# Neighbour sums on VectorE in layers 0 to 2, and a paired TensorE sum in layer 3

## What was changed

In layers 0 to 2 VectorE multiplies all rows of a tile in one instruction and then adds them pairwise, halving their number until one is left, which goes to SBUF (`half`); TensorE makes no sums there. Layer 0 no longer scores one tile ahead. In layer 3 VectorE multiplies all rows in two pieces, and TensorE adds two rows in one product of 512 columns into two halves of a PSUM bank, which VectorE adds to x one after the other; ScalarE's multiplies are gone.

```diff
-    def total_y(self, n):
-        return self.bank(2 + n % 2, 0, D)
+    def total_y(self, L, n):
+        return self.half[:, n % 2, :] if L.n < 3 else self.bank(2 + n % 2)
...
-    def act_spare(self, e, n):
-
-        L = LAYERS[3]
-        g, p = self.rows(L, n), self.few[:, n % 2]
-        e.wait_ge(self.spare_ok, n + 1)
-        for k in range(SPARED):
-            for h in range(4):
-                v = g[:, k, D + 64 * h:D + 64 * h + 64]
-                m = e.activation(v, v, ACT.Copy, scale=p[:, k, h:h + 1])
-        m.then_inc(self.spared)
...
-            if l > 1 or n == 0 or n >= AHEAD:
-                self.act_exp(e, L, n)
-            if l == 1 and n + 1 < AHEAD:
-                self.act_exp(e, L, n + 1)
+            if n and l == 1:
+                self.act_below(e, n - 1)
+            self.act_exp(e, L, n)
             if l == 4:
                 if n + 2 < T:
                     self.act_asked(e, n + 2)
-                if n:
-                    self.act_spare(e, n - 1)
                 continue
-            if n and l == 1:
-                self.act_below(e, n - 1)
...
-        if L.n == 3:
-            a = SPARED
-            e.tensor_tensor(self.few[:, j], p[:, 0:a], wide(total, 1, a), ALU.mult).then_inc(self.spare_ok)
-            e.tensor_tensor(p[:, a:], p[:, a:], wide(total, 1, k + 1 - a), ALU.mult).then_inc(self.normal)
-        elif L.n != 1:
+        if L.n != 1:
...
-    def pieces(self, L, n):
-
-        a, b = SPARED if L.n == 3 else 0, KS[L.order[n]] + 1
-        c = a + DIRECT if self.halved(L, n) else (a + b + 1) // 2
-        return [(a, c), (c, b)] if c < b else [(a, b)]
-
-    def halved(self, L, n):
-
-        return KS[L.order[n]] + 1 - (SPARED if L.n == 3 else 0) > DIRECT + 2
-
-    def partial(self, n):
-        return self.half[:, n % 2, :]
-
-    def vec_weigh(self, e, L, n):
-
-        H, v0 = L.heads, D if L.n == 3 else 0
-        p, parts = self.scores(L, n)[1], self.pieces(L, n)
+    def pieces(self, n):
+
+        b = KS[MIXED[n]] + 1
+        c = (b + 2) // 4 * 2
+        return [(0, c), (c, b)]
+
+    def vec_sum(self, e, L, n):
+
+        vs, g, p = self.vs, self.rows(L, n)[:, :, 0:D], self.scores(L, n)[1]
+        c = KS[L.order[n]] + 1
         if L.n == 1:
             e.wait_ge(self.p_ok, T + n + 1)
         else:
             e.wait_ge(self.normal, self.normals(L, n))
+        v = g.rearrange("p k (h d) -> p k h d", h=L.heads)
+        e.tensor_tensor(v, v, wide(p, 3, L.hd), ALU.mult).then_inc(self.v)
+        while c > 2:
+            e.wait_ge(self.v, vs.up())
+            h = c // 2
+            e.tensor_tensor(g[:, 0:h, :], g[:, 0:h, :], g[:, c - h:c, :], ALU.add).then_inc(self.v)
+            c -= h
+        e.wait_ge(self.v, vs.up())
+        e.tensor_tensor(self.half[:, n % 2, :], g[:, 0, :], g[:, 1, :], ALU.add).then_inc(self.agg)
+
+    def vec_weigh(self, e, n):
+
+        L = LAYERS[3]
+        p, parts = self.scores(L, n)[1], self.pieces(n)
+        e.wait_ge(self.normal, self.normals(L, n))
         for a, b in parts:
-            g = self.rows(L, n)[:, a:b, v0:v0 + D].rearrange("p k (h d) -> p k h d", h=H)
-            if (a, b) == parts[-1] and self.halved(L, n):
-                e.tensor_tensor(g, g, wide(p[:, a:b], 3, L.hd), ALU.mult).then_inc(self.v)
-                e.wait_ge(self.v, self.vs.up())
-                e.tensor_reduce(self.partial(n), self.rows(L, n)[:, a:b, v0:v0 + D].rearrange("p k d -> p d k"), AX,
-                                ALU.add).then_inc(self.weighed)
-            else:
-                e.tensor_tensor(g, g, wide(p[:, a:b], 3, L.hd), ALU.mult).then_inc(self.weighed, 2 // len(parts))
+            g = self.rows(L, n)[:, a:b, D:2 * D].rearrange("p k (h d) -> p k h d", h=4)
+            e.tensor_tensor(g, g, wide(p[:, a:b], 3, L.hd), ALU.mult).then_inc(self.weighed, 2 // len(parts))
...
             e.scalar_tensor_tensor(x, y, self.total[:, n % 2, 0:1], x, ALU.mult, ALU.add).then_inc(self.x_new)
+        elif L.n == 2:
+            e.tensor_tensor(x, x, y, ALU.add).then_inc(self.x_new)
         else:
-            e.tensor_tensor(x, x, y, ALU.add).then_inc(self.x_new)
+            e.tensor_tensor(x, x, y[:, 0:D], ALU.add).then_inc(self.v)
+            e.wait_ge(self.v, vs.up())
+            e.tensor_tensor(x, x, y[:, D:2 * D], ALU.add).then_inc(self.x_new)
...
         for n in range(T):
-            if L.n or n == 0 or n >= AHEAD:
-                self.vec_scores(e, L, n)
-            if L.n == 0 and (n == 0 or n >= AHEAD):
+            self.vec_scores(e, L, n)
+            if L.n == 0:
                 self.vec_places(e, n)
-            if L.n == 0 and n + 1 < AHEAD:
-                self.vec_scores(e, L, n + 1)
-                self.vec_places(e, n + 1)
             if L.n == 1:
                 self.vec_mutual(e, n)
-            if n and (L.n or n >= AHEAD):
+            if n:
                 self.vec_finish(e, L, n - 1)
                 self.vec_stats(e, l, n - 1)
             self.vec_normal(e, L, n)
-            self.vec_weigh(e, L, n)
-            if n and L.n == 0 and n < AHEAD:
-                self.vec_finish(e, L, n - 1)
-                self.vec_stats(e, l, n - 1)
+            self.vec_sum(e, L, n)
...
-    def pe_sum(self, e, L, n):
-
-        g, y, g0 = self.rows(L, n), self.total_y(n), T * L.n + n
-        v0, b = D if L.n == 3 else 0, KS[L.order[n]] + 1
-        parts = self.pieces(L, n)
-        if g0 > 1:
-            e.wait_ge(self.x_new, g0 - 1)
+    def pe_sum(self, e, n):
+
+        L = LAYERS[3]
+        g, y, b, parts = self.rows(L, n), self.total_y(L, n), KS[L.order[n]] + 1, self.pieces(n)
+        two = y.rearrange("p (k d) -> p k d", k=2)
+        e.wait_ge(self.x_new, 3 * T + n - 1)
         for i, (a, c) in enumerate(parts):
-            e.wait_ge(self.weighed, 2 * g0 + (i + 1) * (2 // len(parts)))
-            whole = i == 1 and self.halved(L, n)
-            for k in range(a, a + 1 if whole else c):
-                v = self.partial(n) if whole else g[:, k, v0:v0 + D]
-                x = e.matmul(y, self.ident[:], v, start=(k == parts[0][0]), stop=((whole or k == b - 1) and L.n < 3))
-            if i == 0 and n and L.n in (1, 2):
-                self.pe_hidden(e, L.n + 1, n - 1)
-        if L.n == 3:
-            e.wait_ge(self.spared, n + 1)
-            for k in range(SPARED):
-                x = e.matmul(y, self.ident[:], g[:, k, v0:v0 + D], start=False, stop=(k == SPARED - 1))
+            e.wait_ge(self.weighed, 2 * n + (i + 1) * (2 // len(parts)))
+            for k in range(a, c, 2):
+                o, v = (two, g[:, k:k + 2, D:2 * D]) if k + 1 < c else (y[:, 0:D], g[:, k, D:2 * D])
+                x = e.matmul(o, self.ident[:], v, start=(k == 0), stop=(k + 2 >= b))
         x.then_inc(self.agg)
 
     def pe_layer(self, e, L):
@@ -1611,14 +1576,11 @@
                      stop=True).then_inc(self.met_sum)
             e.wait_ge(self.sym_ok, 1)
         for n in range(T):
-            self.pe_sum(e, L, n)
-            if n and l == 1:
-                self.pe_hidden(e, l, n - 1)
-            if n and l < 4:
-                self.pe_project(e, l, n - 1)
-        if l < 4:
-            self.pe_hidden(e, l, T - 1)
-            self.pe_project(e, l, T - 1)
+            if l < 4:
+                self.pe_hidden(e, l, n)
+                self.pe_project(e, l, n)
+            else:
+                self.pe_sum(e, n)
 
 
 def program(nc, x, adj, W0, a0, W1, a1, weights, biases, phis, Wq, bq, Wk, bk, Wv, bv, out):
```

More of the change, by code:

```diff
@@ L28 @@
 FLOATS = 30088
-SPARED = 3
 LAST = 14
-AHEAD = 28
-DIRECT = 7
 LATE = 4
@@ L494, in __init__ @@
         self.scored, self.p_ok, self.normal = sem("scored"), sem("p"), sem("normal")
-        self.weighed, self.spared, self.agg = sem("weighed"), sem("spared"), sem("agg")
+        self.weighed, self.agg = sem("weighed"), sem("agg")
         self.asked, self.sorted = sem("asked"), sem("sorted")
-        self.spare_ok = sem("spare_ok")
         self.a = sem("a")
@@ L539, in __init__ @@
             self.half = s2("half", [P, 2, D])
-            self.em, self.few = s2("em", [P, 2, D]), s2("few", [P, 2, SPARED, 4])
+            self.em = s2("em", [P, 2, D])
             self.sc = s2("sc", [P, 2, 4 * SLOTS])
@@ L947, in act_below @@
         e.wait_ge(self.agg, n + 1)
-        e.activation(em, self.total_y(n), ACT.Relu, scale=-1.0).then_inc(self.ex_in)
+        e.activation(em, self.total_y(LAYERS[0], n), ACT.Relu, scale=-1.0).then_inc(self.ex_in)
         e.wait_ge(self.ex_in, n + 1)
@@ L1003, in act_layer @@
             self.act_row(e, l, T - 1)
-        else:
-            self.act_spare(e, T - 1)
     def vec_weights(self, e, L):
@@ L1397, in vec_weigh @@
             e.wait_ge(self.normal, self.normals(L, n))
-        for a, b in parts:
-            g = self.rows(L, n)[:, a:b, v0:v0 + D].rearrange("p k (h d) -> p k h d", h=H)
-            if (a, b) == parts[-1] and self.halved(L, n):
```

(17 more changed lines are left out.)

## What the kernel has to compute

```python
h = jnp.maximum(_layernorm(x, axis=-1), 0.0)
x = x + _L0_gnn_ref(h, adj, ...)     # 4 heads, ends in elu
h = jnp.maximum(_layernorm(x, axis=-1), 0.0)
x = x + _L1_gnn_ref(h, adj, ...)     # 1 head: h + att @ node
h = jnp.maximum(_layernorm(x, axis=-1), 0.0)
x = x + _L2_gnn_ref(adj, h, ...)     # 4 heads
h = jnp.maximum(_layernorm(x, axis=-1), 0.0)
x = x + _L3_gnn_ref(h, adj, Wq, bq, Wk, bk, Wv, bv)   # 4 heads, q.k scores
# layer 0, and in kind the others:
alpha = jax.nn.softmax(e, axis=1)                     # e = -inf where adj == 0
out = jnp.einsum('ijh,jhd->ihd', alpha, Wh)
```

## Where the time went without the edit

| | before |
|---|---|
| median of 3 runs | 1787.46 us |
| profiled execution | 1789.32 us, span 1787.5 us |
| GpSimd (POOL) busy | 1113.7 us (62%) |
| VectorE (DVE) busy | 1115.8 us (62%) |
| TensorE (PE) busy | 998.0 us (56%) |
| ScalarE (ACT) busy | 635.3 us (36%) |
| gathers, L750 | 1104, 948 ns each; idle before them 419.9 us, of which "issue" 343.2 us in 1091 times |
| products with the identity, L1597 | 1746 records, 561.7 us |
| chain that ended last | POOL 49%, issue 18%, PE 11%, DVE 8%, ACT 7%, DMA 5% |

### Profiler output for the unedited kernel

How to read it: one execution, slowest core, us unless ns; L and a number is a source line. 1 busy time by engine, 2 the same in 40 slices (tenths; PEclk the granted TensorE clock), 3 DMA queues, 4 the chain that set the end, 5 groups by cost and what they waited for, 6 DMA issues and landing times.

```text
span 1787.5 us, 15694 instructions
## 1 busy us (share of the span) xinstructions
PE 998.0 (56%) x4123; PEld 697.5 (39%) x4124; DVE 1115.8 (62%) x2523; ACT 635.3 (36%) x2069; POOL 1113.7 (62%) x1201
## 2 busy tenths in 40 slices
PE   2666510465676633767677158788884515345455
PEld 1443300344455422545555135455542403234243
DVE  1887660978766636965456188554531929568674
ACT  5787600133334420222233124334442314243343
POOL 1000067777777567777777777777745474777774
PEclk9997555668788865888899579889987767677686
DMA  9999689455555445555455555555647485777773
GB/s 353 384 384 379 207 235 227 119 129 132 131 133 141 114 125 119 137 136 136 134 147 141 135 132 166 149 158 165 174 136 214 141 235 154 224 238 226 239 230 98
DMA packets 171223, 328.81 MB, mean 184 GB/s; under 512 B 39919, under 2 KB 82936, under 8 KB 171129
## 3 DMA queue, kind: packets, MB, share of 16 engines
q0 software_dynamic: 65920, 197.88, 41.3%
q1 hardware_dynamic: 82600, 104.48, 17.7%
q10 hardware_dynamic: 22608, 25.40, 4.2%
HBM read 288.94 MB, written 38.72 MB: 183 GB/s over the span
## 4 chain that ended last, share of the span: by engine, by line
POOL 49%; issue 18%; PE 11%; DVE 8%; ACT 7%; DMA 5%; SPq 1%; ACTq 1%; POOLq 0%; DVEq 0%
POOL s_ring L750 46%; PE ps L1597 5%; ACT s_a L805 3%; DMA s_adj<-in_adj_dram 2%; DMA s_ring<-s_tab,s_idx 2%; PE ps L1571 2%; PE ps L1540 2%; POOL s_pay L737 2%; POOL out_dram L757 1%; DVE s_sc L1290 1%; DVE s_ring L1288 1%; DVE s_ring L1406 1%; PE ps L1576 1%; SPq L600 1%; PE ps L1551 1%
## 5 line engine op out<-in xcount | busy, mean ns | idle before, releaser
L750 POOL DMA_INDIRECT s_ring<-s_tab,s_idx x1104 | 1046.3, 948 | 419.9 <-issue 343.2
L1597 PE MATMUL ps<-s_ring,s_ident 128*128 128x256 f32 x1746 | 561.7, 486 | 529.8 <-DVE s_ring L1406 529.8
L1597 PEld LDWEIGHTS ps<-s_ring,s_ident 128*128 128x128 f32 x1746 | 419.9, 249 | 648.4 <-issue 495.4
L940 ACT ACTIVATE ps<-s_sc,s_least 128x9 f32<-128x9 f32 (+12 forms) x416 | 110.5, 266 | 504.7 <-DVE s_least L1276 268.7
L1406 DVE TENSOR_TENSOR s_ring<-s_ring,ps 128x1792 f32<-128x1792 f32 (+5 forms) x208 | 257.7, 1271 | 4.5
L1272 DVE SCALAR_TENSOR_TENSOR s_sc<-s_ring 128x36 f32<-128x36 f32 (+20 forms) x96 | 18.3, 190 | 251.0 <-DMA s_ring<-s_tab,s_idx 250.7
L737 POOL DMA_INDIRECT s_pay<-s_pay_t,s_rank_i x32 | 31.2, 974 | 222.6 <-DVE s_rank_f L1148 213.1
L1288 DVE TENSOR_TENSOR s_ring<-s_ring,ps 128x2304 f32<-128x2304 f32 (+12 forms) x32 | 87.1, 2721 | 115.4 <-DMA s_ring<-s_tab,s_idx 115.0
L805 ACT ACTIVATE s_a<-s_adj 128x4096 fp8e4<-128x4096 int32 x32 | 115.4, 3610 | 14.3 <-DMA s_adj<-in_adj_dram 14.3
L1403 DVE TENSOR_REDUCE s_half<-s_ring 128x256 f32<-128x768 f32 (+7 forms) x47 | 118.0, 2511 | 1.6
L905 ACT ACTIVATE s_hT<-ps 128x256 f32<-128x256 f32 x96 | 36.9, 384 | 211.2 <-PE ps L1551 210.3
(11 more groups left out here) (186 smaller groups left out, 1235.7 us busy)
## 6 DMA issues: line engine op xcount, KB each, us to landing
s_adj<-in_adj_dram SPq DMA_DIRECT2D x32, 2048.0 KB, 16.3
s_ring<-s_tab,s_idx POOLq DMA_INDIRECT x1104, 3.1
s_tab<-s_tb ACTq DMA_DIRECT2D x32, 256.0 KB, 2.5
s_ring<-s_tab SPq DMA_DIRECT2D x32, 256.0 KB, 3.6
s_ring<-s_pay SPq DMA_DIRECT2D x32, 132.0 KB, 2.4
s_tab<-s_tb ACTq DMA_DIRECT2D x32, 132.0 KB, 2.2
s_ring<-s_tab SPq DMA_DIRECT2D x32, 132.0 KB, 2.3
s_tab<-s_tb ACTq DMA_DIRECT2D x32, 129.0 KB, 2.5
```

The source lines that it names most:

```text
L750: e.indirect_dma_start(g[:, k, 0:L.row], None, table, bass.IndirectOffsetOnAxis(ap=self.idx[:, t, k:k + 1], axis=0)).then_inc(self.gat[n % ...
L940: m = e.activation(p[:, :, h], s[:, :, h], ACT.Exp, bias=self.least[:, j, h:h + 1], scale=-1.0, accum_out=self.total[:, j, h:h + 1])
L1597: x = e.matmul(y, self.ident[:], v, start=(k == parts[0][0]), stop=((whole or k == b - 1) and L.n < 3))
```

## Expected

The prediction took GpSimd's gathers to bound the kernel. A gain of 14 us in layer 2, less 4 in layer 1 and 3 in layer 3, gave about 7 us: 1780 us, between 1758 and 1812.

## Measured

The kernel now needs 4.2% more time.

The changed kernel takes 1860.49 us (median of 10 runs, 1857.81 to 1863.2), the kernel before 1786.35 us beside it: a ratio of 1.0415 with a 95% interval of 1.0395 to 1.0436, 74 us more. The profiled execution has a span of 1858.5 us, 71.0 us over the 1787.5 us of before; its granted TensorE clock has a mean of 0.617, where it was 0.774.

A forecast was written before the change was run, and what follows sets the result against it.

The forecast's parts named there:

- GpSimd bounds the kernel: All four layers: GpSimd issues 1104 gathers, each 948 ns plus a gap of about 0.31 us, some 1390 us.
- VectorE matters only where GpSimd waits: All layers: VectorE and TensorE cost time only in GpSimd's few waits, so the change wins at most about 70 us.
- An add costs 1.03 ns per element and 0.16 us per instruction: VectorE's tree of adds: 2.3 us for eight rows, 3.0 us for ten, which drops a reduce of 1.03 us.
- Layer 2 gains about 14 us: Layer 2's loop falls from 8.90 to 7.6 us per tile, taking about 14 us over the last dozen tiles.
- the wait for the last tables: End of layer 2: GpSimd's wait of 25.2 us for tables, of which about 14 us would go.
- Layers 0 and 1: Tiles under nine rows take VectorE 0.5 to 3 us longer than their gathers; layer 0 no gain, layer 1 about 4 lost.
- Layer 3 loses about 3 us: Layer 3: half the product instructions, no small ScalarE multiplies, more VectorE work (0.8 and 0.4 us); about 3 us lost.
- the waits at the ring: Layer 3: GpSimd still waits at the ring, where 34.4 us went on the last product of a sum.
- The rival: VectorE behind in layer 0 costs 16 us, colder TensorE in layer 3 some 10: near 1806 us; slower had chance 0.30.

## Looking back

### Why the prediction was wrong

The forecast was 1780 us, between 1758 and 1812; the kernel took 1860.5 us. The main cause of the 74 us more than before is that VectorE's adds, which read both inputs from SBUF, hold back GpSimd's gathers. With the adds kept in number and length but their second input taken from PSUM (so that the sums leave the other rows out), the kernel took 1793.0 instead of 1860.5 us, and a gather 948 instead of 1013 ns. In the other direction, the kernel before took 1876.5 instead of 1786.3 us when only the weights of its multiplies were read from SBUF instead of PSUM. The Trainium skill, "SBUF — State Buffer", section "Who interferes with whom", says that a VectorE instruction with two SBUF inputs contends with a GpSimd instruction that reads SBUF, and that one with at most one SBUF input, outside the 2-port modes (`tensor_tensor` has none), does not contend with GpSimd. Both experiments agree, with 1013 and 1038 ns against 948. The same section infers that `tensor_tensor`, the instruction of these adds, leaves the generation of DMA descriptors alone. Here the indirect DMAs that GpSimd issues did wait for it; whether in reading their indices from SBUF or in making descriptors, no run here separates.

Point by point:

- **GpSimd bounds the kernel, 948 ns and a gap of 0.31 us per gather; VectorE matters only where GpSimd waits.** The first half held. The second is the step that failed: the 948 ns were taken as fixed, whatever VectorE does beside them. The gathers grew by 71.8 us in total, in layers 0 to 2 alone, and no wait in the list of waits shows that, because a held gather is counted as busy.
- **An add costs 1.03 ns per element and 0.16 us per instruction, by the 428 ns of an operation with both inputs in SBUF.** That was right for VectorE: 512 elements took 692 ns, and 687 with one input in PSUM. But this row tells only what VectorE pays. What to look at was the length of the gathers beside such operations. In the kernel before these were too few to move the mean, but its trace already held the effect: its longest gather began during an operation of VectorE with two inputs in SBUF, and ended 0.82 us after it.

```profile
1000.73 0.95 DVE L1017 TENSOR_TENSOR s_bx<-s_bx,s_bs 1x768 f32<-1x768 f32 x1
...
1001.12 1.38 POOL L750 DMA_INDIRECT s_ring<-s_tab,s_idx  x1 [0.30 <-issue]
```

- **Layer 2 gains about 14 us, its loop falling from 8.90 to 7.6 us per tile without TensorE's sums.** The mechanism was right, the size of one term was not: the loop's projection was left at its 1.72 us. With the sums gone, TensorE's granted clock fell to 0.68 of full speed at the end of layer 2, from 0.93, between its levels of 1.2 and 2.4 GHz; the projection took 3.78 us and the loop 10.2. The wait for the last tables grew from 25.2 to 38.6 us instead of shrinking. With three more products per tile to keep TensorE busy, the projection took 1.98 us and the loop 7.9, close to the estimate, and the kernel became 29.6 us faster. With the PSUM input as well, the wait for the last tables was 14.5 us, 10.7 less than before, where about 14 had been forecast.
- **Layers 0 and 1: VectorE falls behind the gathers, no gain in the one, 4 us lost in the other.** Not so. With the second input in PSUM, and the same VectorE work, the two layers took 350.1 and 345.8 us, against 356.8 and 352.7 before: 6.7 and 6.9 us gained.
- **Layer 3 loses about 3 us.** From the first gather behind its last tables to the end it went from 415.4 to 417.1 us, 1.7 lost; the waits at the ring stayed (34.4 and 35.7 us). What the paired products did by themselves was not tested; the whole layer moved by no more than that.
- **The rival, VectorE behind in layer 0 and a colder TensorE in layer 3, near 1806 us.** Neither happened where it was put: layer 0 was shorter than before once the gathers were not held, and in layer 3 the granted clock went only from 0.71 to 0.70. The colder TensorE did come, in layers 0 to 2, and counted at the end of layer 2.

Taken together: the changed kernel without both costs, with the second input in PSUM (its sums leave the other rows out) and the added products, took 1763.8 us, 22.4 us less than before. The held gathers (67.5 us) and the clock (29.6 us) turned a gain into a loss of 74. The added products brought the clock at the end of layer 2 to between 0.95 and 0.99, above the 0.93 of before, so a part of the 29.6 us is more than a mere undoing; how large a part is open.

### What to carry to other kernels

Where GpSimd issues the DMAs that bound a kernel, look at each VectorE instruction that runs beside them for how many of its inputs lie in SBUF: the same instruction with one input in PSUM cost the gathers nothing here, with two in SBUF it lengthened them by about a quarter of its own time in the adds (71.8 of 275.5 us) and by over a third in the longer multiplies (99.4 of 271.7 us). It shows as longer gathers and not as a wait. Price a new instruction by what it does to its neighbours' rows and not by its own row alone. And when work is taken off TensorE, price what is left on it again at its lower clock, above all where that lies in a loop from tile to tile.

### What the runs showed of the hardware

Only one side paid. Of the 69 adds of 512 elements, 59 began during a gather and 10 did not, and both took 692 ns in the mean, so a gather under way did not hold an add in any way that can be seen (with the second input in PSUM the same add took 687 ns). A gather that an add held ended 0.81 to 0.84 us after the add did; the 70 gathers that were under way when an add began, and had not themselves begun during one, kept their 945 ns. One gather took 3.82 us: it began 0.36 us into the longest form of the adds, 3072 elements, which takes 3.36 us. In layers 0 and 1 of the changed kernel the granted clock was 0.50 throughout, the lower of the two levels; TensorE had 78.4 and 123.2 us of work in 371.7 and 372.1 us there, after the identity products had gone.
